# Feed-forward products by Strassen's seven block products, s and output transposed, in a fused attention and feed-forward layer on eight cores

## The diff under test

Strassen's scheme on two-by-two blocks, with seven block products instead of eight, is used for the three feed-forward products. The left factor is a weight tile of 2048 rows by 256 columns, cut in four blocks; the right factor is activations, 2048 rows by 1024 tokens, cut in four. A unit is one such product: seven block products of eight 128 x 512 matmuls each, accumulated in three PSUM banks. VectorE forms the sums of weight blocks and combines the products; VectorE at the start, and GpSimd later, form the sums of activation blocks. There are two passes of 1024 tokens. In each, the 8192 inner columns are taken in four chunks of 2048: 8 gate and 8 up units, then 8 down units whose result is added to an accumulator that goes to DRAM and back between chunks. The feed-forward result is transposed (features by tokens), and so are s, the copy of x for the last addition, and the output; the output projection thus swaps its two operands and works on 512 columns instead of 256.

```diff
+def ffn_units():
+    seq = []
+    for p in range(2):
+        for c in range(4):
+            for j in range(1 if c else 0, 8):
+                seq += [("G", p, c, j), ("U", p, c, j)]
+            if c < 3:
+                seq += [("G", p, c + 1, 0), ("U", p, c + 1, 0)]
+            seq += [("D", p, c, h) for h in range(8)]
+    return seq
+
+
+UNITS = ffn_units()
+NU = len(UNITS)
+PLACE = {unit: u for u, unit in enumerate(UNITS)}
+
+
...
+    xb = sbC("xb", [128, 7, 8, 512], BF16)
+    fb = sbC("fb", [128, 9, 7, 512], BF16)
+    wr = [sbC(f"wr{i}", [128, 4, 8, 128], BF16) for i in range(3)]
+    wp = [sbC(f"wp{i}", [128, 2, 8, 128], BF16) for i in range(2)]
+    wqd = [sbC(f"wqd{i}", [128, 3, 8, 128], BF16) for i in range(2)]
+    dh = [sbC(f"dh{i}", [128, 2, 512], F32) for i in range(3)]
+    acc = [sbC(f"acc{i}", [128, 4, 512], F32) for i in range(2)]
...
-                                wo_sl[sl % 2][:, kq, :], start=(kq == 0), stop=(kq == 15))
+                ins = pe.matmul(ps[:], wo_sl[sl % 2][:, kq, 128 * half:128 * (half + 1)],
+                                qa_sb[(b + 1) % 2][:, kq, :], start=(kq == 0), stop=(kq == 15))
...
-                for k in range(16):
-                    pe.matmul(gps[:], wg_sl[sl % 2][:, k, 128 * (i % 4):128 * (i % 4 + 1)],
-                              xnT_sl[:, k, :], start=(k == 0), stop=(k == 15))
-                if i % 4 == 0:
-                    pe.wait_ge(wu_landed[sl % 2], 16 * (sl // 2 + 1))
-                for k in range(16):
-                    ins = pe.matmul(ups[:], wu_sl[sl % 2][:, k, 128 * (i % 4):128 * (i % 4 + 1)],
-                                    xnT_sl[:, k, :], start=(k == 0), stop=(k == 15))
...
+        def right(u, blk, k):
+            kind, p, c, j = UNITS[u]
+            if kind == "D":
+                return fb[:, f_slot(p, c, k), blk, :]
+            return xb[:, blk, k, :]
+
+        def product(u, ps, left, blk, start, ks=range(8)):
+            for k in ks:
+                ins = pe.matmul(ps[:], left[:, k, :], right(u, blk, k),
+                                start=(start and k == 0), stop=(k == 7),
+                                skip_group_check=True)
+            return ins
+
...
+        def m4_waits(u):
+            kind, p, c, j = UNITS[u]
+            if u >= 3:
+                pe.wait_ge(c22_done, u - 2)
+            pe.wait_ge(wr_landed[u % 3], 16 * (u // 3 + 1))
+            x_ready(u, 1)
+
...
+        def m1_waits(u):
+            if u >= 2:
+                pe.wait_ge(h_done, u - 1)
+                kind, p, c, j = UNITS[u - 2]
+                if kind == "G":
+                    pe.wait_ge(silu_done, 4 * nth(u - 2, "G") + 2)
+                if kind == "D" and c == 0:
+                    pe.wait_ge(firstcopy_done, 2 * nth_first(u - 2) + 2)
+            x_ready(u, 2)
+
...
+        def m4(u):
+            m4_waits(u)
+            kind, p, c, j = UNITS[u]
+            if kind == "D":
+                pe.wait_ge(fcomb_done, 32 * p + 8 * (c + 1))
+            product(u, x_bank(u), wr[u % 3][:, 2], 3, True).then_inc(m4_done, 1)
+
+        def m5(u):
+            m5_waits(u)
+            product(u, y_bank(u), wp[u % 2][:, 1], 1, True).then_inc(m5_done, 1)
+
+        def m1(u):
+            m1_waits(u)
+            product(u, z_bank(u), wp[u % 2][:, 0], 0, True).then_inc(m1_done, 1)
+
+        def m3(u):
+            pe.wait_ge(d_done, u + 1)
+            x_ready(u, 3)
+            product(u, y_bank(u), wr[u % 3][:, 1], 2, False).then_inc(m3_done, 1)
+
+        def m2(u):
+            pe.wait_ge(x1_done, u + 1)
+            pe.wait_ge(wqd_done, u + 1)
+            product(u, x_bank(u), wqd[u % 2][:, 0], 4, False).then_inc(m2_done, 1)
+
+        def m7(u):
+            pe.wait_ge(e_done, u + 1)
+            x_ready(u, 5)
+            product(u, z_bank(u), wqd[u % 2][:, 2], 6, False).then_inc(m7_done, 1)
+
+        def m6(u):
+            kind, p, c, j = UNITS[u]
+            if kind == "G":
+                pe.wait_ge(silu_done, 4 * nth(u, "G") + 1)
+            elif kind == "U":
+                pe.wait_ge(fuse_done, 4 * nth(u, "U") + 1)
+            elif c == 0:
+                pe.wait_ge(firstcopy_done, 2 * nth_first(u) + 1)
+            else:
+                pe.wait_ge(added_done, 2 * nth_later(u) + 1)
+            product(u, y_bank(u), wqd[u % 2][:, 1], 5, False).then_inc(m6_done, 1)
+
...
+        for u in range(NU + 1):
+            if u < NU and own_slot(u):
+                m3(u - 1)
+                m2(u - 1)
+                m7(u - 1)
+                m6(u - 1)
+                first_alone(u)
+                continue
+            if u < NU:
+                m4(u)
+            if u >= 1:
+                m3(u - 1)
+            if u < NU:
+                m5(u)
+            if u >= 1:
+                m2(u - 1)
+            if u < NU:
+                m1(u)
+            if u >= 1:
+                m7(u - 1)
+                m6(u - 1)
 
...
-        def scale_down(tch, pr, u):
...
+        def left_p(u):
+            v.wait_ge(wr_landed[u % 3], 16 * (u // 3 + 1))
+            if u >= 2:
+                v.wait_ge(m5_done, u - 1)
+                v.wait_ge(m1_done, u - 1)
+            r = flat(wr[u % 3][:, :, :, :])
+            v.tensor_tensor(flat(wp[u % 2][:, :, :, :]), r[:, 1:2, :].broadcast_to([128, 2, 1024]),
+                            r[:, 2:4, :], ALU.add).then_inc(wp_done, 1)
+
+        def left_q(u):
+            v.wait_ge(wr_landed[u % 3], 16 * (u // 3 + 1))
+            if u >= 2:
+                v.wait_ge(m2_done, u - 1)
+                v.wait_ge(m7_done, u - 1)
+                v.wait_ge(m6_done, u - 1)
+            r = flat(wr[u % 3][:, :, :, :])
+            q = flat(wqd[u % 2][:, :, :, :])
+            v.tensor_tensor(q[:, 0, :], r[:, 0, :], r[:, 2, :], ALU.add)
+            v.tensor_tensor(q[:, 1:3, :], r[:, 0:4:3, :], r[:, 1:3, :],
+                            ALU.subtract).then_inc(wqd_done, 1)
+
...
+        def fused(u, blk, src, i):
+            kind, p, c, j = UNITS[u]
+            q = 8 * c + j
+            f = fb[:, f_slot(p, c, j), blk, :]
+            return v.scalar_tensor_tensor(f, src, su_sb[:, 2 * q + i:2 * q + i + 1], f,
+                                          ALU.mult, ALU.mult).then_inc(fuse_done, 1)
+
...
+        def use_12(u):
+            kind, p, c, j = UNITS[u]
+            if kind == "U":
+                v.wait_ge(m3_done, u + 1)
+                v.wait_ge(silu_done, 4 * nth(u, "G"))
+                fused(u, 5, y_bank(u)[:], 0)
+            elif kind == "D" and c:
+                dn, t = acc_of(u)
+                acc_ready(u)
+                v.wait_ge(m3_done, u + 1)
+                v.tensor_tensor(t[:, 1, :], y_bank(u)[:], t[:, 1, :], ALU.add).then_inc(added_done, 1)
+
+        def make_d(u):
+            v.wait_ge(x1_done, u + 1)
+            v.wait_ge(m5_done, u + 1)
+            v.tensor_tensor(dh[u % 3][:, 0, :], dh[u % 3][:, 0, :], y_bank(u)[:],
+                            ALU.subtract).then_inc(d_done, 1)
+
+        def use_21(u):
+            kind, p, c, j = UNITS[u]
+            v.wait_ge(m2_done, u + 1)
+            if kind == "U":
+                fused(u, 6, x_bank(u)[:], 1)
+            elif kind == "D" and c:
+                dn, t = acc_of(u)
+                v.tensor_tensor(t[:, 2, :], x_bank(u)[:], t[:, 2, :], ALU.add).then_inc(added_done, 1)
+            v.wait_ge(e_done, u + 1)
+            v.tensor_tensor(dh[u % 3][:, 1, :], dh[u % 3][:, 1, :], x_bank(u)[:],
+                            ALU.subtract).then_inc(h_done, 1)
+
...
+        def make_e(u):
+            v.wait_ge(m1_done, u + 1)
+            v.wait_ge(d_done, u + 1)
+            if u >= 3:
+                h_free(u - 3)
+            v.tensor_tensor(dh[u % 3][:, 1, :], dh[u % 3][:, 0, :], z_bank(u)[:],
+                            ALU.add).then_inc(e_done, 1)
+
+        def make_11(u):
+            kind, p, c, j = UNITS[u]
+            v.wait_ge(m7_done, u + 1)
+            if kind == "D":
+                dn, t = acc_of(u)
+                acc_ready(u)
+                if c:
+                    v.wait_ge(dadd_done, nth_later(u) + 1)
+                src = t[:, 0, :] if c else dh[u % 3][:, 0, :]
+                v.tensor_tensor(t[:, 0, :], src, z_bank(u)[:], ALU.add).then_inc(c11_done, 1)
+                return
+            v.wait_ge(e_done, u + 1)
+            v.tensor_tensor(dh[u % 3][:, 0, :], dh[u % 3][:, 0, :], z_bank(u)[:],
+                            ALU.add).then_inc(c11_done, 1)
+            if kind == "U":
+                v.wait_ge(c11_done, u + 1)
+                fused(u, 4, dh[u % 3][:, 0, :], 0)
+
+        def make_22(u):
+            kind, p, c, j = UNITS[u]
+            v.wait_ge(m6_done, u + 1)
+            if kind == "D":
+                dn, t = acc_of(u)
+                if c:
+                    v.wait_ge(hadd_done, nth_later(u) + 1)
+                else:
+                    v.wait_ge(h_done, u + 1)
+                src = t[:, 3, :] if c else dh[u % 3][:, 1, :]
```

(202 more changed lines are left out.)

463 lines of the change are left out of this document (239 added, 224 removed).

## The program it belongs to

```python
x  = L0_attn_x                       # (1, 16384, 2048) float32
xn = layernorm(x)
s  = attention(xn)                   # 16 heads of 128, 4 key heads, window 512, then out @ wo
gate = silu((xn @ w_gate) * s_gate)  # w_gate, w_up: int8 (2048, 8192)
up   = (xn @ w_up) * s_up
ffn  = ((gate * up) @ w_down) * s_down   # w_down: int8 (8192, 2048)
return x + s * silu(ffn)
```

## Where the time went without the edit

| | before |
|---|---|
| time, median of 3 runs | 4409.27 us (4407.59 to 4416.4) |
| the profiled execution: its span, slowest core | 4407.5 us |
| spans of the 8 cores | 4376.1 to 4407.5 us |
| TensorE busy | 3751.8 us (85%), 20,244 matmuls |
| VectorE busy | 1012.5 us (23%) |
| ScalarE busy | 784.6 us (18%) |
| GpSimd busy | 502.7 us (11%) |
| mean granted TensorE clock | 0.944 to 0.950 of full speed |
| transfers | 605.16 MB, mean 137 GB/s |

### Profiler output for the unedited kernel

One profiled execution on the slowest core, in us unless ns is written; L12 is line 12 of the kernel. 1 busy time (PEld: TensorE's weight loads), 2 busy tenths in 40 slices (PEclk: granted clock), 3 DMA queues, 4 the chain that ended last, 5 costly groups with the idle time before them and its releaser, 6 DMA issues.

```text
span 4407.5 us, 52358 instructions; the slowest of 8 cores (4376.1 to 4407.5 us)
## 1 busy us (share of the span) xinstructions
PE 3751.8 (85%) x20244; PEld 1866.1 (42%) x20244; DVE 1012.5 (23%) x1806; ACT 784.6 (18%) x1414; POOL 502.7 (11%) x730
## 2 busy tenths in 40 slices
PE   3477778778788599999879998889999888999987
PEld 1234346346356344444334443334444333444433
DVE  3337356356354011110121110111111011111011
ACT  1218236236144000000000000000000000000000
POOL 0000000000000100002210001220000221000122
PEclk9698999989999799999999999999999999999999
DMA  4461466555556865555555556555555655555354
GB/s 116 109 87 59 74 90 126 82 85 114 86 86 98 205 161 152 152 153 173 164 156 152 153 153 187 164 167 151 153 153 153 181 165 170 153 153 153 96 165 146
DMA packets 520080, 605.16 MB, mean 137 GB/s; under 512 B 17312, under 2 KB 426912, under 8 KB 510368
## 3 DMA queue, kind: packets, MB, share of 16 engines
q0 software_dynamic: 473184, 490.85, 48.8%
q1 hardware_dynamic: 46656, 110.97, 7.7%
HBM read 446.63 MB, written 41.94 MB: 111 GB/s over the span
## 4 chain that ended last, share of the span: by engine, by line
PE 77%; DMA 10%; DVE 5%; issue 4%; ACT 3%; DVEq 0%; ACTq 0%; POOL 0%; SPq 0%; POOLq 0%
PE gu L420 20%; PE gu L425 20%; PE dnp L439 9%; PE gu L439 9%; PE pj L311 4%; PE wop L375 4%; DMA wd<-wd 2%; PE pj L269 2%; DMA wqs<-wq 2%; DMA wkv<-wv 2%; PE pj L285 2%; DMA srl<-s_scr 1%; DMA s_scr<-srow 1%; PE ptp L343 1%; PE pv L357 1%
## 5 line engine op out<-in xcount | busy, mean ns | idle before, releaser
L420 PE MATMUL gu<-xnT,wg 128*128 128x512 bf16 x4096 | 933.7, 381 | 85.2 <-DVE epi L567 61.6
L425 PE MATMUL gu<-xnT,wu 128*128 128x512 bf16 x4096 | 927.3, 379 | 6.4 <-DMA wu<-wu 6.4
L420 PEld LDWEIGHTS gu<-xnT,wg 128*128 128x128 bf16 x4096 | 402.4, 98 | 575.3 <-issue 97.5
L425 PEld LDWEIGHTS gu<-xnT,wu 128*128 128x128 bf16 x4096 | 401.1, 98 | 491.0 <-issue 8.8
L439 PE MATMUL dnp<-wd,fuse 128*128 128x512 bf16 x2048 | 537.7, 385 | 71.6 <-DMA wd<-wd 42.0
L439 PE MATMUL gu<-wd,fuse 128*128 128x512 bf16 x2048 | 537.2, 384 | 33.0 <-DVE epi L567 33.0
L591 DVE SCALAR_TENSOR_TENSOR fuse<-gu,suc,fuse 128x512 bf16<-128x512 f32 x256 | 192.1, 750 | 1605.1 <-ACT fuse L709 1605.1
L709 ACT ACTIVATE fuse<-gu,sgc 128x512 bf16<-128x512 f32 x256 | 176.0, 687 | 1582.3 <-PE gu L425 1582.3
L892 POOL DMA_DIRECT2D wd<-wd x512 | 270.8, 529 | 788.1 <-PE gu L439 772.5
L439 PEld LDWEIGHTS dnp<-wd,fuse 128*128 128x128 bf16 x2048 | 201.0, 99 | 327.9 <-issue 99.6
L439 PEld LDWEIGHTS gu<-wd,fuse 128*128 128x128 bf16 x2048 | 202.0, 99 | 285.5 <-issue 49.5
(11 more groups left out here) (70 smaller groups left out, 2259.3 us busy)
## 6 DMA issues: line engine op xcount, KB each, us to landing
wg<-wg POOLq DMA_DIRECT2D x64, 2048.0 KB, 8.1
wu<-wu POOLq DMA_DIRECT2D x64, 2048.0 KB, 12.2
wd<-wd POOLq DMA_DIRECT2D x512, 256.0 KB, 2.7
wqs<-wq POOLq DMA_DIRECT2D x32, 1024.0 KB, 11.3
wos<-wo POOLq DMA_DIRECT2D x32, 1024.0 KB, 11.4
x<-x SPq DMA_DIRECT2D x28, 1024.0 KB, 6.8
s_scr<-srow SPq DMA_DIRECT2D x128, 128.0 KB, 2.0
srl<-s_scr SPq DMA_DIRECT2D x64, 256.0 KB, 4.9
```

Of the source, the lines that this page charges most:

```text
L420: pe.matmul(gps[:], wg_sl[sl % 2][:, k, 128 * (i % 4):128 * (i % 4 + 1)], xnT_sl[:, k, :], start=(k == 0), stop=(k == 15))
L425: ins = pe.matmul(ups[:], wu_sl[sl % 2][:, k, 128 * (i % 4):128 * (i % 4 + 1)], xnT_sl[:, k, :], start=(k == 0), stop=(k == 15))
```

## Expected

TensorE was taken to bound the feed-forward block: 2320 + 70 + 65 = 2455 us, 450 fewer. With 25 us off the output projection, 4409 - 450 - 25 = 3934, say 3940 us, range 3870 to 4070.

## On the chip

Change in run time: -4.1%.

| | before | after |
|---|---|---|
| time, median of 6 runs | 4408.73 us | 4281.62 us (4225.12 to 4489.86) |
| the profiled execution: time, span of the slowest core | 4407.5 us span | 4244.49 us, 4242.9 us span |
| ratio after / before | | 0.9586 (95% interval 0.9504 to 0.9668) |
| TensorE busy | 3751.8 us, 20,244 matmuls | 3463.4 us, 17,684 matmuls |
| VectorE busy | 1012.5 us | 2372.3 us |

The kernel became faster by about 4%, not by the 11% forecast.

The account below looks back on a forecast made before the run.

Parts of the forecast that it names:

- TensorE bounds the stage, 12.1 us a unit, 2320 us: Feed-forward: TensorE is the bound; 192 units of 56 matmuls, 10,752 instead of 12,288, take 2320 us, removing 330 us.
- VectorE fits under 12.1 us: Feed-forward units: VectorE needs at most 10.4 (gate), 13.3 (up) and 11.7 us (later down); gate and up average below TensorE.
- Transfers give 16 to 17 us a unit in the last chunk and nothing in the middle chunks, 70 us in all: Down units: 5.2 MB each in the last chunk takes 16 to 17 us; sixteen such units cost 70 us more.
- Start, borders and tail 65 us: Feed-forward: start, chunk borders, tail and GpSimd's sums together add 65 us.
- The output projection saves 25 us: Last output projection, 112 us with TensorE busy 77: half as many, larger stores save about 25 us.
- The rival of the prediction: Feed-forward units: VectorE's in-order work, waits and GpSimd's sums make 15.5 us a unit, 4480 us; chance of slower 0.04.

## Afterwards

### Why the forecast of 3940 us was wrong in size and right in direction

The change made the kernel faster, 4225 to 4244 us against 4409 us, mainly because TensorE, which bounds the feed-forward stage, does 10,752 matmuls instead of 12,288 at an unchanged 0.216 us: 331 us. It gave back about half of that, and the main cause is an order on GpSimd. In each turn of its loop it waits for the reload of unit u's accumulator, adds one product to it (`add_d(u)` in the diff), and only then does the addition that unit u-1's store needs (`add_h(u - 1)`). So store, reload and additions form one chain for each unit, and two accumulator buffers work like one. With nothing but `add_d` moved one turn later, the kernel took 4052.5 and 4056.0 us.

**TensorE bounds the stage, 12.1 us a unit, 2320 us: right.** Gate and up units and the first chunk's down units run at exactly 12.1 us, TensorE 100% busy.

**VectorE fits under 12.1 us: right.** It was busy 8.5 us a unit in gate and up units (135.7 of 193.4 us for sixteen). The price of 0.69 us for a 512-column operation held (684 ns); sums of bfloat16 weights cost less than the bound I used, which was that price for every 512 columns: 1.22 us for 2048 columns where GpSimd is quiet. The Trainium skill, "VectorE: DVE Perf Modes", in its perf-mode tier table, gives 1224 ns for this operation; the trace agrees.

**Transfers give 16 to 17 us a unit in the last chunk and nothing in the middle chunks, 70 us in all: this step failed.** It reckoned bytes and the store and reload of one buffer, and never asked in which order GpSimd waits. Eight free units would be 97 us. Measured: 225 us, 28 us a unit, in the first pass's last chunk, 219 us for the second's last eight units and the end, and 115 us in the second chunk. Beyond 12.1 us a unit that is 250 us in the two last chunks with the end of the kernel, and about 80 us in the four middle groups of down units with the units just behind them. The queues were half idle in that chain (share 0.54). With `add_d` one turn later the middle groups took 96.8 us on the cores at full clock, the last chunk's units 17.2 us on average in the first pass, at 261 GB/s, and the last eight with the end 153 us: about 75 us beyond 12.1 us a unit when the end is taken off, against the 70 us forecast. That this average meets the 16 to 17 us is in part luck. The steady units were about 20 us apart, and what spaced them was not the accumulator's store and reload but a circle through the one buffer of x: its load, 13.5 us, the addition of x on GpSimd, 5 us, and the next load. The chain of waits shows this circle; a second buffer for x was not tried. With s and x loaded only once, 3.1 MB instead of 5.2 MB a unit, and the old order, units still stood 21 us apart and the kernel took 4139 to 4153 us; with `add_h(u - 1)` merely put ahead of `add_d(u)` it took 4116 us. Leaving out GpSimd's sums of activation blocks for the second pass changed the mended last chunk by 4 us only (133.8 against 137.5 us). In the chain as it stood they held up two weight sums of VectorE ahead of the addition of x (3.85 and 5.06 us instead of 0.68 and 1.22 us), which is most of the difference between the first pass's units, 34 to 38 us apart, and the second's, 28 to 31.

**Start, borders and tail 65 us: too small by about 23 us.** The start, from the last output-projection matmul to the first evicted product, was 35 us; the borders around the last chunks were 31 us together, which is what the kernel with the late `add_d` leaves over when the other parts are taken off; and 22 us passed after the last matmul. With the order mended the stage took 2485 to 2502 us on four cores (2521 to 2535 us on the other four, at a lower clock), against 2455 us forecast and 2685 to 2717 us of the change as it stands.

**The output projection saves 25 us: wrong in sign.** I looked only at the part behind the attention, where 4 to 5 us were saved on average of the cores, and put the attention groups, in which three quarters of it run interleaved, at no change without a reason. There sixteen 512-column matmuls in one bunch, 3.6 us, made two groups 10 to 15 us longer each (195 to 198 us against 183 to 186 us), and the feed-forward stage began 31 us later on the slowest core, 27 us on average. The projection alone put into the kernel before made it at least 34 us slower (4451.3 against 4416.8 us), of which 21 us lay ahead of the feed-forward stage and 13 us, unexplained, in it. The same matmuls in two bunches of eight gave groups of 172 and 173 us, and with `add_d` late a kernel of 3970.3 and 3980.3 us.

These steps are the whole gap on the slowest core: 259 us in the feed-forward stage (2714 against 2455 us), about 235 of them in the transfers' term and 23 in start, borders and tail, and 52 us ahead of it (it begins at 1529 us instead of 1502 less 25). The rival of the prediction, VectorE between the products lifting every unit to 15.5 us, did not happen: nearly all of the loss sits in 48 of 192 units and just behind them.

### What to carry to other kernels

When a helper engine serves several overlapped units, write down for each of its turns what it waits for, and look for a wait on the younger unit that stands ahead of work which the older unit needs: there double buffering is lost, whatever the transfer rates say. A long wait of one engine for a quick operation of another, with the queues half idle, is the mark of it, and moving one instruction is the test. When work is interleaved between the steps of a latency-bound pipeline, its bunch size is part of its price: the same 512-column matmuls made an attention group 12 us longer than before in bunches of sixteen and 12 us shorter in bunches of eight. And when one circle is mended, look for the next: here it was a buffer of x that is loaded only after its last use, 20 us a unit where TensorE needs 12.1 us.

### What the runs showed of the hardware that was not expected

**VectorE's operations with two inputs from SBUF stop while GpSimd computes; those with one input in PSUM do not.** Timeline of the kernel after, VectorE and GpSimd (start, us, engine, line):

```profile
4103.08 5.49 POOL L1300 TENSOR_TENSOR acc<-acc,xrl 128x1024 f32<-128x1024 f32 x2 [3.31 <-DVE acc L853]
...
4105.77 0.68 DVE L785 TENSOR_TENSOR dh<-dh,bk 128x512 f32<-128x512 f32 x1
4106.37 3.29 DVE L718 TENSOR_TENSOR wp<-wr 128x2048 bf16<-128x2048 bf16 x1
```

The operations with one input in PSUM keep their 0.68 us in the middle of GpSimd's additions, the one with both inputs in SBUF takes 3.29 us instead of 1.22 us and ends 1.1 us after GpSimd does, as if it had started only then. Over the whole kernel 110 of the 192 weight sums of L718 overlap no GpSimd computation and average 1.22 us; the longest of the others took 6.36 us, and the mean of all is 2.18 us. Most of the delayed ones end 1.09 us after the last GpSimd addition that they overlap. No operation with a single input from SBUF met GpSimd's computation in this trace. The Trainium skill, "GPSIMD Engine Reference", section on key points, says that GpSimd shares its SBUF interfaces with VectorE, with contention for such operations; the trace agrees, and here the wait lasted to the end of the GpSimd instruction, or of several without a gap between them.

**A granted clock between the two levels, by die.** With `add_d` one turn later, the busy time by stretch within one down unit on a core of one die, with TensorE at work throughout:

```profile
2112.00:2117.00 5.00, 4.91 (x20) 2.06 (x19) 2.58 (x4) 0.60 (x1) 0.00 (x0) 0.81 0.56 231
2118.00:2123.00 5.00, 5.00 (x25) 2.29 (x24) 3.27 (x5) 0.00 (x0) 2.42 (x2) 1.00 0.96 344
```

The clock was 0.81 of full speed, matmuls 0.263 us apart instead of 0.216 us, for about 5 to 8 us in most down units, which so took 12.9 to 13.5 us; gate and up units had full clock (1.00 between 1900 and 2060 us on all eight cores). All four cores of this die had such stretches, and none of the other die, which ran its down units of these chunks at 12.1 us. The Trainium skill, "TensorE: Matmul & The Clock Gate", section on seeing it yourself, tells of a limiter that takes a whole die to 13/16 (0.81) once three of its cores run dense matmuls, and holds it there while the load lasts. The level and the die-wide reach agree; the holding does not in this execution, since its eight cores ran gate and up units back to back at 1.00, and here the clock came back within a unit with TensorE at work throughout.

**A lower clock with larger bunches.** In the attention groups the granted clock was 0.93 with 256-column matmuls in every second step, 0.89 with sixteen 512-column ones in every fourth, and 0.99 with eight in every second: the longest score matmuls were 635 ns in the groups with bunches of sixteen, 634 ns in the kernel before, and 380 ns with bunches of eight (379 and 380 ns in the median), so some of the former two ran at the lower level (1.2 of 2.4 GHz). The length of a bunch alone does not explain it: the sixteen 256-column matmuls took 1.91 us every 5.8 us, the eight 512-column ones 1.89 us every 5.6 us. That idle time behind the bunches brings the clock down was not tried by itself.
